# One ring of four PSUM banks for decays and states in a selective-scan and expert kernel

## The diff under test

All 64 states use the ring of four banks, and each scan is written by chunk; a VectorE state takes its decay's place, a GpSimd state still goes to `h`. The product by C of a VectorE state is issued behind the next scan in all bodies. The evictions of x_proj move from ScalarE to VectorE; softplus and dt_proj move to step 8 of body 0; two of the four high-weight copies move to body 1 (ScalarE), and two of the low-weight subtractions too (GpSimd). The first downs of a sequence move one body earlier and the others by a step; one row of 12 dummy matmuls becomes 3.

```diff
     CHR = 6
     DA = 3
     LEAD = 4
-    DLEAD = 3
     TLAG = 2
     HALF = NS // 2
     FIRST = 2
...
     ]
 
 
-    HIGH_AT = {5: (0,), 6: (1,), 9: (2,), 11: (3,)}
-
-
-    LOW_AT = [9, 10, 11, 12, 13, 14]
-    LOW_THEN = [3, 4]
+    HIGH_AT = {6: (0,), 7: (1,)}
+
+
+    LOW_AT = [8, 9, 10, 11]
+    LOW_THEN = [3, 4, 5, 6]
 
     def on_dve(b, n):
         return n in ON_DVE[b]
...
         hps = bank("hps")
         yb = bank("yb")
         wb = [bank(f"wb{k}") for k in range(3)]
-        first_banks = dab + [hps]
+
+        ring = dab + [hps]
 
         ld_in, ld_ctx0, ld_ctx, ld_x, ld_col = sem("ld_in"), sem("ld_ctx0"), sem("ld_ctx"), sem("ld_x"), sem("ld_col")
         ld_consts, warm_ready, diag_ready = sem("ld_consts"), sem("warm_ready"), sem("diag_ready")
...
                         inv_std(b - 1)
                     if not on_dve(b, n):
                         c_times_h(b, n)
-                    if not ffn and n == 8:
+                    if not ffn and n == 7:
                         low_router()
                     if not ffn and n in LOW_AT:
                         low_weights(LOW_AT.index(n))
...
                     last = act.activation(u[:, b, c, :], wb[k][:, c * L:(c + 1) * L], ACT.Silu, bias=convb[:, c:c + 1])
                 last.then_inc(w_read[k], 1)
 
-            def x_proj_out(b):
-                k = bank_of("xp", b)
-                act.wait_ge(w_full[k], nth("xp", b) + 1)
-                act.activation(xs[:, b, :], wb[k][0:XW, 0:L], ACT.Copy).then_inc(w_read[k], 1)
-
             def softplus(b):
                 k = bank_of("dt", b)
                 act.wait_ge(w_full[k], nth("dt", b) + 1)
...
                     last = act.activation(delta[:, b, c, :], wb[k][:, c * L:(c + 1) * L], ACT.Softplus, bias=dtb[:, c:c + 1])
                 last.then_inc(w_read[k], 1)
 
-            def first_decay(n):
-
-                if n >= len(first_banks):
-                    act.wait_ge(chd_ready, n - len(first_banks) + 1)
-                dst = halves(first_banks[n % len(first_banks)][:, :])
+            def decay(b, n):
+                g = NS * b + n
+                if n == 0 and b > 0:
+                    act.wait_ge(w_read[bank_of("dt", b)], nth("dt", b) + 1)
+                if g >= len(ring):
+                    pb, pn = (g - len(ring)) // NS, (g - len(ring)) % NS
+                    if on_dve(pb, pn):
+                        act.wait_ge(chd_ready, dve_before(pb, pn) + 1)
+                    else:
+                        act.wait_ge(scan_done, g - len(ring) + 1)
+                dst = halves(ring[g % len(ring)][:, :])
                 for c in range(EC):
-                    last = act.activation(dst[:, c, :], delta[:, 0, c, :], ACT.Exp, scale=a_neg[:, c, n:n + 1])
-                last.then_inc(da_ready, 1)
-
-            def decay(b, n):
-                if b == 0:
-                    return first_decay(n)
-                g = NS * b + n
-                r = g - NS
-                dst = halves(dab[r % DA][:, :])
-                if n == 0:
-                    act.wait_ge(w_read[bank_of("dt", b)], nth("dt", b) + 1)
-                if r < DA:
-                    act.wait_ge(chd_ready, NS - len(first_banks) + r + 1)
-                    act.activation(dst[:, :, 0:1], warm[:, 0:EC].unsqueeze(2), ACT.Copy)
-                else:
-                    act.wait_ge(scan_done, g - DA + 1)
-                for c in range(EC):
-                    last = act.activation(dst[:, c, 1:L], delta[:, b, c, 1:L], ACT.Exp, scale=a_neg[:, c, n:n + 1])
+                    last = act.activation(dst[:, c, :], delta[:, b, c, :], ACT.Exp, scale=a_neg[:, c, n:n + 1])
                 last.then_inc(da_ready, 1)
 
             def z_silu(b):
...
             def body(b):
                 ffn, proj = b > 0, b + 1 < B
                 for n in range(NS):
-                    lead = DLEAD if ffn else len(first_banks)
-                    if n + lead < NS:
-                        decay(b, n + lead)
-                    elif proj and n + lead - NS < DA:
-                        decay(b + 1, n + lead - NS)
+                    if n + len(ring) < NS:
+                        decay(b, n + len(ring))
+                    elif proj:
+                        decay(b + 1, n + len(ring) - NS)
                     if not ffn and n == 2:
                         act.preload_act_table_set(SILU_SET)
                         for k in range(1, B):
                             conv_silu(k)
                         z_silu(0)
                         act.preload_act_table_set(EXP_SET)
-                    if not ffn and n == 4:
-                        for k in range(1, B):
-                            x_proj_out(k)
-                    if not ffn and n == 7:
+                    if not ffn and n == 8:
                         act.preload_act_table_set(SOFTPLUS_SET)
                         for k in range(1, B):
                             softplus(k)
...
                         z_turned(0)
                     if ffn and n == 0:
                         skip_product(b)
+                    if b == 1 and n < EC:
+                        high_weights(EC + n)
                     if b >= 2 and n == 0:
                         hidden_out(b - 2, 2)
                     if b >= 2 and n == 1:
...
             for c in range(EC):
                 act.wait_ge(w_full[c], 1)
                 act.activation(u[:, 0, c, :], wb[c][:, 0:L], ACT.Silu, bias=convb[:, c:c + 1]).then_inc(w_read[c], 1)
-            x_proj_out(0)
             act.preload_act_table_set(SOFTPLUS_SET)
             for c in range(EC):
                 act.wait_ge(w_full[c], 2)
...
             act.wait_ge(a_ready, 1)
             act.wait_ge(w_read[0], 2)
             act.wait_ge(w_read[1], 2)
-            for n in range(len(first_banks)):
+            for n in range(len(ring)):
                 decay(0, n)
             body(0)
             body(1)
...
 
         @block.vector
         def _(dve):
-            def z_stats():
+            def z_rows(first, last):
                 dve.wait_ge(ld_x, 16)
-                for k in range(B * TC):
+                for k in range(first, last):
                     dve.bn_stats(zst[:, k, :], x_sb[:, k // TC, k % TC, :]).then_inc(zchain, 1)
+
+            def z_sums():
                 for k in range(B * TC):
                     dve.wait_ge(zchain, B * TC)
                     dve.bn_aggr(zmv[:, k, :], zst[:, k, :]).then_inc(zchain, 1)
...
                    .then_inc(zn_ready, 1)
 
             def scan(b, n):
+
                 g = NS * b + n
                 dve.wait_ge(da_ready, g + 1)
                 dve.wait_ge(dbu_ready, g + 1)
-                if on_dve(b, n):
-                    if dve_before(b, n) > 0:
-                        dve.wait_ge(chd_ready, dve_before(b, n))
-                    dst = hps[:, :]
-                else:
+                in_bank = halves(ring[g % len(ring)][:, :])
+                dst = in_bank
+                if g < FIRST:
+                    dst = halves(h[:, HR - FIRST + n, :])
+                elif not on_dve(b, n):
                     k = pool_before(b, n)
                     if k >= HR:
                         dve.wait_ge(chp_ready, k - HR + 1)
-                    dst = h[:, k % HR, :]
-                dve.tensor_tensor_scan(dst, dab[(g - NS) % DA][:, :], dbu[:, g % RING, :], 0.0, ALU.mult, ALU.add)\
-                   .then_inc(scan_done, 1)
-
-            def first_scan(n):
-
-                dve.wait_ge(da_ready, n + 1)
-                dve.wait_ge(dbu_ready, n + 1)
-                in_bank = halves(first_banks[n % len(first_banks)][:, :])
-                dst = halves(h[:, HR - FIRST + n, :]) if n < FIRST else in_bank
+                    dst = halves(h[:, k % HR, :])
                 for c in range(EC):
-                    last = dve.tensor_tensor_scan(dst[:, c, :], in_bank[:, c, :], halves(dbu[:, n % RING, :])[:, c, :], 0.0,
+                    last = dve.tensor_tensor_scan(dst[:, c, :], in_bank[:, c, :], halves(dbu[:, g % RING, :])[:, c, :], 0.0,
                                                   ALU.mult, ALU.add)
                 last.then_inc(scan_done, 1)
 
             def c_times_h(b, n):
                 g = NS * b + n
                 dve.wait_ge(scan_done, g + 1)
-                src, row = halves(hps[:, :] if b > 0 else first_banks[n % len(first_banks)][:, :]), row_of(c_rows, b, n)
+                src, row = halves(ring[g % len(ring)][:, :]), row_of(c_rows, b, n)
                 if g < FIRST:
                     bank_k = bank_of("c_first", 0)
                     dve.wait_ge(w_full[bank_k], nth("c_first", 0) + 1)
...
                 dve.wait_ge(dbu_ready, FIRST)
                 dve.sem_inc(w_read[k], 1)
 
+            def x_proj_out(b):
+                k = bank_of("xp", b)
+                dve.wait_ge(w_full[k], nth("xp", b) + 1)
+                dve.tensor_copy(xs[:, b, :], wb[k][0:XW, 0:L]).then_inc(w_read[k], 1)
+
             def gate_y(b):
 
```

(28 more changed lines are left out.)

## The computation

```python
# x (4, 256, 256), ctx (4, 256, 128)
xi = einsum('ed,bld->bel', in_proj_w, ctx)
u = silu(causal_depthwise_conv4(xi, conv_w) + conv_b)
dt_lo, Bm, Cm = split(einsum('ke,bel->bkl', x_proj_w, u))        # 8, 16, 16 rows
delta = softplus(einsum('er,brl->bel', dt_proj_w, dt_lo) + dt_proj_b)
A = -exp(A_log)
# for each t:
state = state * exp(d_t[..., None] * A) + (d_t * u_t)[..., None] * B_t[:, None, :]
y_t = einsum('ben,bn->be', state, C_t)
y = (y + D * u) * silu(layernorm(x))
x = x + tanh(g_xattn) * y
xn = layernorm(x)
w = top2_normalised(softmax(xn @ router_w))
x = x + tanh(g_ffn) * sum_e w_e * ((silu(xn @ gate_e) * (xn @ up_e)) @ down_e)
```

## Where the time went without the edit

| what | us |
|---|---|
| median of 3 runs (195.59 to 196.48) | 195.65 |
| the profiled execution | 196.15 |
| its span | 194.4 |
| PE busy | 161.6 (83%) |
| DVE (VectorE) busy | 150.8 (78%) |
| POOL (GpSimd) busy | 133.3 (69%) |
| ACT (ScalarE) busy | 119.6 (62%) |
| POOL `dbu` L356, 62 of them | 78.0, mean 1279 ns |
| ACT decays L486, 96 of them | 41.0, mean 464 ns |
| DVE scans L675 into `conv_h` and `hps`, 48 | 29.8 and 28.1 |
| DVE scans L685 of body 0 that are listed, 20 | 12.7, mean 679 ns |
| PE dummy matmuls L1097, 62 records | 10.9, mean 353 ns |

### One profiled run, no edit

The page is one execution under the profiler, slowest core; times in us unless marked ns, Lnnn a source line. Parts: engine busy times, 40 slices in busy tenths (PEclk is TensorE's granted clock), DMA queues, the critical chain, the costliest instruction groups (busy, mean ns, idle before and its releaser), DMA issues.

```text
span 194.4 us, 2815 instructions
## 1 busy us (share of the span) xinstructions
PE 161.6 (83%) x922; PEld 136.3 (70%) x922; DVE 150.8 (78%) x296; ACT 119.6 (62%) x245; POOL 133.3 (69%) x127
## 2 busy tenths in 40 slices
PE   7779986962809995996979979978896999989994
PEld 7648973851609974884768758767775888878883
DVE  0788995958999498899997898999699897364410
ACT  3359389999764346965947398585648942262320
POOL 1165897799997959686899999999999740200000
PEclk9996999788555899999999999999999999999999
DMA  5904999499445005600500850000010000010001
GB/s 153 326 28 164 381 428 406 130 422 425 182 192 217 0 0 216 217 3 0 216 3 5 264 216 0 2 3 2 0 54 3 0 0 0 0 57 0 0 19 35
DMA packets 6797, 23.18 MB, mean 119 GB/s; under 512 B 1144, under 2 KB 4096, under 8 KB 4736
## 3 DMA queue, kind: packets, MB, share of 16 engines
q1 hardware_dynamic: 5168, 21.69, 29.7%
q10 hardware_dynamic: 1616, 1.33, 2.2%
HBM read 21.84 MB, written 1.18 MB: 118 GB/s over the span
## 4 chain that ended last, share of the span: by engine, by line
PE 28%; DVE 20%; POOL 19%; ACT 17%; issue 10%; DMA 3%; DVEq 0%; SPq 0%; POOLq 0%
POOL dbu L356 12%; PE wb L1068 5%; POOL ch L366 5%; PE yb L952 3%; DVE conv_h L675 3%; DVE hps L675 3%; PE wb L1007 3%; ACT dab L486 3%; DMA conv_h<-in_conv_w_t 3%; PE wb L1097 3%; PE wb L1009 2%; PE wb L1008 2%; DVE raw_gs L807 2%; ACT dab L469 2%; DVE dab L685 2%
## 5 line engine op out<-in xcount | busy, mean ns | idle before, releaser
L356 POOL TENSOR_TENSOR dbu<-du,b_rows 128x512 f32<-128x512 f32 x62 | 78.0, 1279 | 2.7 <-DMA b_rows<-bc_hbm 2.5
L486 ACT ACTIVATE dab<-delta,a_neg 128x255 f32<-128x255 f32 x96 | 41.0, 464 | 29.6 <-DVE conv_h L675 15.8
L952 PE MATMUL yb<-consts_sb,ch 128*128 128x128 f32 x256 | 41.4, 300 | 10.3 <-DVE ch L707 8.9
L952 PEld LDWEIGHTS yb<-consts_sb,ch 128*128 128x128 f32 x256 | 33.9, 155 | 17.1 <-DVE ch L707 11.4
L366 POOL TENSOR_TENSOR ch<-conv_h,c_rows 128x512 f32<-128x512 f32 x25 | 32.0, 1280 | 9.5 <-DVE conv_h L675 9.5
L675 DVE TENSOR_TENSOR_SCAN conv_h<-dab,dbu 128x512 f32<-128x512 f32 x25 | 29.8, 1206 | 0.0
L675 DVE TENSOR_TENSOR_SCAN hps<-dab,dbu 128x512 f32<-128x512 f32 x23 | 28.1, 1224 | 1.8 <-ACT dab L486 0.5
L1007 PE MATMUL wb<-whi,ctx_hi 128*128 128x512 f32 x56 | 24.1, 430 | 4.3 <-ACT raw_gs L539 3.6
L1068 PE MATMUL wb<-down_sb,raw_gs 128*128 128x256 f32 x112 | 25.9, 380 | 0.3 <-DVE raw_gs L807 0.3
L1068 PEld LDWEIGHTS wb<-down_sb,raw_gs 128*128 128x128 f32 x112 | 20.5, 190 | 2.9 <-DVE raw_gs L807 0.5
L1009 PE MATMUL wb<-whi,ctx_lo 128*128 128x512 f32 x56 | 22.0, 393 | 0.0
(11 more groups left out here) (150 smaller groups left out, 261.4 us busy)
## 6 DMA issues: line engine op xcount, KB each, us to landing
b_rows<-bc_hbm SPq DMA_DIRECT2D x7, 1024.0 KB, 5.2
c_rows<-bc_hbm SPq DMA_DIRECT2D x7, 1024.0 KB, 4.6
raw_gs<-in_w_gate_up SPq DMA_DIRECT2D x1, 2048.0 KB, 12.8
x_sb<-in_x ACTq DMA_DIRECT2D x1, 1024.0 KB, 8.2
down_sb<-in_w_down SPq DMA_DIRECT2D x1, 1024.0 KB, 16.6
out<-x_sb SPq DMA_DIRECT2D x3, 256.0 KB, 2.2
conv_h<-in_conv_w_t SPq DMA_DIRECT2D x1, 512.0 KB, 4.9
b_rows<-bc_hbm SPq DMA_DIRECT2D x1, 512.0 KB, 6.3
```

What stands on the lines that cost most here:

```text
L356: gp.tensor_tensor(halves(dbu[:, g % RING, :]), du[:, b % 2, :, :], row_of(b_rows, b, n), ALU.mult)\
L486: last = act.activation(dst[:, c, 1:L], delta[:, b, c, 1:L], ACT.Exp, scale=a_neg[:, c, n:n + 1])
L952: return pe.matmul(yb[:, o:o + P], src[:, c, t * P:(t + 1) * P], ident, start=start, stop=stop, is_transpose=True)
```

## Timing with the edit

The edit cost 6.7% of the run time.

The changed kernel took 209.03 us (median of 4 runs, 207.94 to 210.28) against 195.84 us for the kernel before: a ratio of 1.067, 95% interval 1.0595 to 1.0745. It is 13.2 us slower; 193.3 us with a range to 196.4 was forecast.

The account below looks back on a forecast made before the run. Body 0 was taken as a chain of ScalarE exponentials and VectorE scans, body 1 as bound by VectorE, bodies 2 and 3 by GpSimd. Sum: 195.65 - 1 - 1 - 1.8 + 1.4 = 193.3 us, range 190.6 to 196.4.

Parts of the forecast that it names:

- the price of the late gate block: Bodies 2 and 3: decay waits for state 8's product behind scan 9, some 1.7 us later; 0.7 us each lost.
- the way to slower: Gate block 1.7 us later twice and clock rising late after fewer dummies eat body 1's gains: about 197 us; slower 0.15.
- The late rise of the clock: Body 1: fewer dummies possibly make the clock rise later, so 1.8 us is counted where about 2.6 us of dummies go.
- 1 for scan and product in body 1: Bodies 1 to 3: about 0.3 us saved at some 12 places, less scans by chunk; roughly 1 us, nearly all body 1.
- 1 for body 0: Body 0: 0.7 us off VectorE's wait for ScalarE, and 0.3 us from the first eviction leaving ScalarE.
- 1.8 for the dummies: Body 1, chain ahead of the normalised rows: three quarters of 3.56 us of dummy matmuls go; 1.8 us counted.
- 0.7 and part of 1: 0.7 us from body 0's shorter wait for ScalarE; 1 us from scan and product order, nearly all in body 1.
- The first eviction of x_proj on VectorE: Body 0: this eviction leaving ScalarE saves 0.3 us.
- Where two VectorE states follow each other: Body 1: a step takes 2.09 us; body 0's order needs 1.77 us, saving about 0.3 us at each place.
- Scans by chunk cost: Bodies 1 to 3: about 0.06 us for each of 48 scans by chunk.
- The reordered downs: TensorE's downs in their new order, and the tail, count nothing.

Follow-up runs that it names:

- The five kernels made from the change: The change with gate block ahead (198.12 us), also hidden rows (195.85), also router (193.55), also normalised rows (193.47); or with only TensorE's order put back (207.84).

## Afterwards

### Why the prediction was wrong

**The main cause.** In the changed kernel a decay is written four states ahead into the bank of a state whose product VectorE issues only behind the next scan. ScalarE waits for that product at the head of its queue, and what stands behind waits too: the gate block (ScalarE's table load and its evictions of the gates) in step 8 of each of three bodies, and after it the evictions of the turned, that is transposed, hidden rows. The gate block starts 1.82 us later in body 2, TensorE's gap ahead of the gates grows from 0.94 to 3.16 us, its clock falls to half, and the gates, the hidden products and all that follows come later. With that one decay issued behind the gate block, and the rest of the change kept, the kernel took 198.1 us against 209.0: 10.9 of the 13.2 us. The kernel before with nothing but a wait of 1.26 us ahead of each gate block took 207.0 us against 195.8, so a late gate block makes a loss of this size by itself.

**The step that failed: the price of the late gate block.** The prediction saw the decay wait for the product behind scan 9 and put the delay at 1.7 us a body; it was 1.82 us in body 2. Then it counted only 0.7 us of it, in two bodies, 1.4 us in all, where taking the late decay away gave 10.9 us. Three things are wrong with that.

- It took the delay to be partly hidden, because GpSimd was busy 17.92 of 18 us. But GpSimd's products need scans that stand behind VectorE's hidden products (gate times up), which need the gates. GpSimd's work in body 2 is 34.7 us before and after; the body took 35.47 us before and takes 40.30 now, and GpSimd waits 19.4 us in all for scans (9.5 before).
- It left TensorE's clock out of bodies 2 and 3. The gates behind a gap of 3.16 us start 0.43 us apart and not 0.23, so table load to first hidden product takes 7.08 us and not 5.55: 1.53 us that stand in no queue, and 1.47 and 1.61 us in bodies 1 and 3. With the wait of 1.26 us alone put into the kernel before, 3.8 us of wait became 11.2 us; in its trace 5.8 us are this clock. The Trainium skill, "TensorE: Matmul & The Clock Gate", section "What's actually happening", says that the array runs at half rate by default and that activity releases it; the trace agrees: behind TensorE's 3.16 us of standing still the granted clock is 0.71 in the 5.79 us after the table load, against 1.00 in the 4.26 us there before the change, and it comes back while the gates run.
- It looked at one place in two bodies. The same wait stands ahead of the gate block of body 1 too (3.34 us), and at more steps: 3.08 us ahead of the second eviction of hidden rows in body 2, whose turned rows and downs TensorE now has ahead of the last states (3.40 us gap, downs at the lower clock), and 2.54 us ahead of the router's exponential in body 1. With the evictions of hidden rows issued ahead of their decays too the kernel took 195.9 us, 2.3 less, and with the router's exponential as well 193.6 us, 2.3 less again.

**What was named as the way to slower.** The late gate block coming through in full was the right mechanism; its time of 197 us was far too low, since it added the 1.7 us twice, with no lower clock behind the late gates, no third body and no second hold-up. The late rise of the clock that it named was the one after fewer dummies.

**The gains were there in part.** With gate block, hidden rows and router issued ahead of their decays, and all else of the change kept, the kernel took 193.6 us against 196.0 on that chip: ratio 0.985, 1.9 to 3.8 us less. Gains of 3.8 us were forecast (1 for scan and product in body 1, 1 for body 0, 1.8 for the dummies). That 193.6 lies near the 193.3 forecast for the change is luck: it is another kernel. By parts:

- Body 0: the wait for ScalarE fell from 2.88 to 1.45 us while the three evictions took 1.06 us of VectorE. From the first product of delta and u to the gating of the first sequence the change needs 40.29 us (17.15 to 57.44) against 42.10 (15.07 to 57.17): 1.8 us less, with the first steps of body 1 in it; 0.7 and part of 1 were forecast. The five kernels made from the change need 40.2 to 40.5 us.
- The first eviction of x_proj on VectorE was to give 0.3 us and gave none: behind it stand four row statistics and 16 small operations, and they now end last. With the change and TensorE's order put back, delta was ready at 14.42 us (14.97 before), yet the product of delta and u started at 15.24 us against 15.07. The other kernels with this eviction on VectorE started it later still.
- Where two VectorE states follow each other a step takes 1.76 us (118.87 to 120.63) against 2.09, as forecast. Scans by chunk cost what was forecast too: scans in a row start 1.17 us apart (96.66, 97.83, 99.00) and before 1.11 us (93.05, 94.16): 0.06 us each. VectorE's busy time rose by 1.0 us in all, evictions included.
- The dummies: three quarters of the 3.56 us row were to come off body 1. In the change VectorE's wait for the normalised rows fell by only 0.4 us, since in step 3 they too stand behind a decay that waits for a product; from the first sequence's gating to those rows it takes 9.35 us, and took 9.93. Of the 1.8 us counted, 0.6 came. With that decay put behind the rows the stretch is 8.33 us and the wait 1.10 us, but in bodies 2 and 3 the wait grows by 0.6 to 0.7 us each, and the kernel's time stays at 193.5 us. Fewer dummies alone were not tried.

The reordered downs, counted as nothing, cost little while the gate block is late: with TensorE's order put back the kernel took 207.8 us against 209.0, with intervals that overlap. Neither fewer dummies nor scans by chunk were taken back by themselves, but the kernel of 193.6 us keeps both, and TensorE's new order, and is faster than the kernel before, so none of the three makes the loss by itself.

### What to carry to other kernels

When a buffer gets a later last reader, follow the wait to the engine that refills it, and list what stands behind the refill in that engine's queue: a refill that nobody needs yet goes behind the work that others wait for. Price a delay ahead of matmuls at the clock that its gap leaves behind, and take a body's most busy engine for its bound only after asking whether its inputs come through the thing that is delayed.

### What the runs showed of the hardware

TensorE's clock fell behind gaps of a few microseconds, and not always behind the same gap. With gaps of 0.79 us ahead of the gates, and of 0.55 and 0.94 us with four transposes between them in the kernel before, the granted clock stayed at 1.00. After 3.16 us in body 2 of the change, and after 0.54 and 2.19 us with four transposes between them in the run with the wait alone, it was at its lower level (1.2 GHz of 2.4) for the next gates and came back by itself within them. But a gap does not fix the level. Behind the same 2.58 us in body 1 the matmuls start 0.23 us apart in the change:

```profile
75.03 0.48 PE L993 MATMUL wb<-whi,ctx_hi 128*128 128x512 f32 x1 [2.58 <-DVEq L779]
75.34 0.39 PE L994 MATMUL wb<-wlo,ctx_hi 128*128 128x512 f32 x1
75.57 0.39 PE L995 MATMUL wb<-whi,ctx_lo 128*128 128x512 f32 x1
```

and 0.43 us apart in the change with TensorE's order put back:

```profile
73.31 0.77 PE L993 MATMUL wb<-whi,ctx_hi 128*128 128x512 f32 x1 [2.58 <-DVEq L779]
73.88 0.63 PE L994 MATMUL wb<-wlo,ctx_hi 128*128 128x512 f32 x1
74.31 0.63 PE L995 MATMUL wb<-whi,ctx_lo 128*128 128x512 f32 x1
```

In body 2 of the latter, behind a gap of 3.47 us, the first four matmuls of the gates (119.66 to 120.45) still ran at the upper level and fell to the lower one from the fifth on.

ScalarE's queue showed no instruction passing one that waits: the last gate that the table load of the gate block waits for ended on TensorE before 117.5 us in body 2 of the changed kernel, yet the load starts right as the held decay ends (118.98 + 0.88, then 119.88 us). The Trainium skill, "TensorE: Matmul & The Clock Gate", section "Step-by-step: what each phase is for", says that TensorE is the only engine that reorders, and only its weight loads; the trace agrees for ScalarE.
